# One-hots of edge counts stored with the blocks innermost

### What does this kernel compute?

```
# three times, with mean over incoming edges
deg   = segment_sum(ones, dst)
neigh = segment_sum(h[src], dst) / max(deg, 1)
h     = h @ Ws_self[l] + neigh @ Ws_neigh[l] + bs[l]     # relu but for the last
x     = layernorm(x + h)
# then once
edge  = f(h_s[src], h_v[src], edge_attr, edge_weight)    # messages
agg   = segment_sum(edge, dst)
out   = layernorm(x + products(agg))
```

### What was edited?

The two one-hot buffers are kept as [value, block] where they were [block, value], with 26 columns for 25 blocks (the last column is set to 1000 and matches nothing). The table they are compared with is spread out once, in bf16, with each number repeated 26 times. The columns of codes are padded to 26 for each tile. PE picks one block out of a buffer, every 26th bf16 value, for both its stationary and its moving operand. The table shares its space with buffers that are used later, so the first load of the payload rows is issued after the wait for the places.

```diff
+COLS = BLOCKS + 1
-    scat_row = sb("scat_row", [P, 2, PIECE, PAY])
-    over_m = sb("over_m", [P, TILES, EXTRAS])
+    late_sb = sb("late", [P, 4096], F16)
+    hot_iota = Region(late_sb[:, :], 8192).take(P, [TN, COLS], BF16)
+    late = Region(late_sb[:, :], 8192)
+    scat_row = late.take(P, [2 * PIECE, PAY]).rearrange("p (a b) k -> p a b k", a=2)
+    over_m = late.take(P, [TILES, EXTRAS])
...
-    oh_b = [high.take(P, [BLOCKS, TN], BF16) for _ in range(2)]
-    oh_c = [high.take(P, [BLOCKS, CODES], BF16) for _ in range(2)]
+    oh_b = [high.take(P, [TN, COLS], BF16) for _ in range(2)]
+    oh_c = [high.take(P, [CODES, COLS], BF16) for _ in range(2)]
-    col_b = high.take(P, [GB, EP], BF16)
-    col_c = high.take(P, [GB, EP], BF16)
+    col_b = high.take(P, [TILES, COLS], BF16)
+    col_c_sb = sb("col_c", [P, TILES * COLS], BF16)
+    col_c = col_c_sb[:, :].rearrange("p (t a) -> p t a", a=COLS)
...
-            load_rows(0)
             pool.wait_ge(s_place, 1)
+            load_rows(0)
...
-                    last = pe.matmul(p_b[n % 2][0:TN, b * CODES:(b + 1) * CODES], oh_b[tb % 2][:, first + b, :], oh_c[tb % 2][:, first + b, :], start=True, stop=True)
+                    last = pe.matmul(p_b[n % 2][0:TN, b * CODES:(b + 1) * CODES], oh_b[tb % 2][:, :, first + b], oh_c[tb % 2][:, :, first + b], start=True, stop=True)
...
+                for col in (col_b, col_c):
+                    dve.memset(col[:, :, BLOCKS:COLS], 1000.0)
+                ch.link(dve.tensor_copy(hot_iota, node_iota[:, :].unsqueeze(2).broadcast_to([P, TN, COLS])))
...
-                dve.tensor_tensor(oh_b[tb % 2], col_b.rearrange("p g e -> p (g e)")[:, tb * BLOCKS:(tb + 1) * BLOCKS].unsqueeze(2).broadcast_to([P, BLOCKS, TN]),
-                                  node_iota[:, :].unsqueeze(1).broadcast_to([P, BLOCKS, TN]), ALU.is_equal).then_inc(s_ohb, 1)
+                dve.tensor_tensor(oh_b[tb % 2], col_b[:, tb, :].unsqueeze(1).broadcast_to([P, TN, COLS]), hot_iota, ALU.is_equal).then_inc(s_ohb, 1)
...
-                dve.tensor_tensor(oh_c[tb % 2], col_c.rearrange("p g e -> p (g e)")[:, tb * BLOCKS:(tb + 1) * BLOCKS].unsqueeze(2).broadcast_to([P, BLOCKS, CODES]),
-                                  node_iota[:, :].unsqueeze(1).broadcast_to([P, BLOCKS, CODES]), ALU.is_equal).then_inc(s_ohc, 1)
+                dve.tensor_tensor(oh_c[tb % 2], col_c[:, tb, :].unsqueeze(1).broadcast_to([P, CODES, COLS]), hot_iota, ALU.is_equal).then_inc(s_ohc, 1)
```

More of the change, by code:

```diff
@@ L163, in gnn_kernel @@
     zero_row = sb("zero_row", [P, BINS])
-    scat_row = sb("scat_row", [P, 2, PIECE, PAY])
-    over_m = sb("over_m", [P, TILES, EXTRAS])
+    late_sb = sb("late", [P, 4096], F16)
[3 more added lines that the diff above has]
+    over_m = late.take(P, [TILES, EXTRAS])
+    tile_m = late.take(1, [EXTRAS, TILES])
     steps = sb("steps", [P, EXTRAS])
@@ L168, in gnn_kernel @@
     more_end = sb("more_end", [P, TILES])
-    tile_m = sb("tile_m", [1, EXTRAS, TILES])
     tile_f = sb("tile_f", [1, EXTRAS])
@@ L761, in load_rows @@
                 pool.dma_start(scat_row[:, k % 2, :, :], rows[:, k * PIECE:(k + 1) * PIECE, :]).then_inc(s_pay[k % 2], 16)
+            pool.wait_ge(s_place, 1)
             load_rows(0)
-            pool.wait_ge(s_place, 1)
             pool.wait_ge(s_fill, 16 * TILES)
@@ L1181, in columns @@
                 for b, col in enumerate((col_b, col_c)):
-                    act.activation(col[:, 0:GB - 1, :], p_b[b][:, 0:(GB - 1) * EP].rearrange("p (g e) -> p g e", e=EP), ACT.Copy).then_inc(s_cols, 1)
+                    act.activation(col[:, 0:TILES - TILES // GB, 0:BLOCKS], p_b[b][:, 0:(GB - 1) * EP].rearrange("p (t a) -> p t a", a=BLOCKS), ACT.Copy).then_inc(s_cols, 1)
                 act.wait_ge(s_ctp[1], 1)
                 for b, col in enumerate((col_b, col_c)):
-                    act.activation(col[:, GB - 1, :], p_b[0][:, b * P:b * P + EP], ACT.Copy).then_inc(s_cols, 1)
+                    act.activation(col[:, TILES - TILES // GB:TILES, 0:BLOCKS], p_b[0][:, b * P:b * P + EP].rearrange("p (t a) -> p t a", a=BLOCKS), ACT.Copy).then_inc(s_cols, 1)
             transposed(0, ACT.Copy)
```

### What did one profiled run look like?

The page is one execution under the profiler, slowest core; times in us unless marked ns, Lnnn a source line. Parts: engine busy times, 40 slices in busy tenths (PEclk is TensorE's granted clock), DMA queues, the critical chain, the costliest instruction groups (busy, mean ns, idle before and its releaser), DMA issues.

```text
span 2151.1 us, 23694 instructions
## 1 busy us (share of the span) xinstructions
PE 1930.5 (90%) x8445; PEld 1230.8 (57%) x8445; DVE 1285.5 (60%) x1981; ACT 596.0 (28%) x1380; POOL 1076.0 (50%) x1054
## 2 busy tenths in 40 slices
PE   6788879999999999999999989999857788888886
PEld 3344445555555555555555556666536567776775
DVE  4878869768873333333333344554325678888785
ACT  1354532200000000000000000110124566666763
POOL 4000000000018878888888864078877777666660
PEclk9899989999999999999999989999878899999997
DMA  4134334322223323323222245344533343332330
GB/s 136 60 144 157 138 142 166 132 94 83 82 83 103 101 91 109 100 90 95 90 91 91 66 136 183 131 160 178 179 117 92 100 111 93 100 93 83 97 89 19
DMA packets 106497, 236.97 MB, mean 110 GB/s; under 512 B 21066, under 2 KB 47497, under 8 KB 106376
## 3 DMA queue, kind: packets, MB, share of 16 engines
q1 hardware_dynamic: 71800, 175.92, 23.6%
q0 software_dynamic: 34576, 59.48, 10.3%
HBM read 161.52 MB, written 73.79 MB: 109 GB/s over the span
## 4 chain that ended last, share of the span: by engine, by line
PE 56%; DVE 14%; POOL 12%; DMA 10%; issue 5%; ACT 1%; SPq 1%; DVEq 0%; POOLq 0%; ACTq 0%
PE low L1046 26%; PE mid L890 16%; POOL sort L813 8%; PE low L1080 6%; DMA adj<-table 5%; POOL table L783 3%; DMA abuf<-adj 2%; PE mid L1058 2%; DVE table L1468 1%; DVE table L1474 1%; DMA st_in<-states 1%; PE top L985 1%; DVE abuf L1483 1%; PE low L1095 1%; PE mid L860 1%
## 5 line engine op out<-in xcount | busy, mean ns | idle before, releaser
L1046 PE MATMUL low<-table,abuf 125*125 125x512 f16 x3750 | 856.1, 384 | 0.0
L1046 PEld LDWEIGHTS low<-table,abuf 125*125 125x125 bf16 x3750 | 510.9, 138 | 301.4 <-issue 38.5
L890 PE MATMUL mid<-wbuf,h_t 128*125 128x512 f32 x1200 | 565.8, 608 | 2.3 <-issue 1.6
L778 POOL DMA_INDIRECT by_src<-scat_row,sort x416 | 478.9, 1151 | 126.1 <-issue 118.5
L783 POOL DMA_INDIRECT table<-msg_table,wbuf x300 | 317.4, 1058 | 137.3 <-issue 83.2
L1080 PE MATMUL low<-table,wbuf 128*125 128x256 f32 x900 | 256.0, 443 | 107.0 <-DVE table L1771 107.0
L890 PEld LDWEIGHTS mid<-wbuf,h_t 128*125 128x125 f32 x1200 | 216.5, 191 | 206.6 <-issue 198.8
L770 POOL TENSOR_TENSOR scat_row<-scat_row 128x64 f32<-128x64 f32 x26 | 20.5, 788 | 589.3 <-DVE sort L1645 588.8
L1080 PEld LDWEIGHTS low<-table,wbuf 128*125 128x125 f32 x900 | 195.9, 221 | 156.2 <-DVE table L1771 118.3
L1483 DVE TENSOR_TENSOR abuf<-abuf,row_scale 125x3125 bf16<-125x3125 bf16 (+3 forms) x84 | 256.7, 3061 | 28.2 <-DMA abuf<-adj 28.2
L1532 DVE SCALAR_TENSOR_TENSOR y<-low,inv_deg,st_in 125x512 f32<-125x512 f32 x75 | 56.3, 750 | 331.8 <-PE low L1046 270.4
(11 more groups left out here) (208 smaller groups left out, 1682.7 us busy)
## 6 DMA issues: line engine op xcount, KB each, us to landing
abuf<-adj SPq DMA_DIRECT2D x75, 762.9 KB
adj<-table SPq DMA_DIRECT2D x25, 762.9 KB
states<-st_out SPq DMA_DIRECT2D x75, 250.0 KB
st_in<-states SPq DMA_DIRECT2D x75, 250.0 KB
early_rows<-sort POOLq DMA_DIRECT2D x25, 384.0 KB, 4.6
table<-early_rows SPq DMA_DIRECT2D x25, 384.0 KB, 7.3
by_src<-scat_row,sort POOLq DMA_INDIRECT x416, 3.3
by_src<-blank SPq DMA_DIRECT2D x25, 252.0 KB, 7.6
```

The source lines that it names most:

```text
L778: pool.indirect_dma_start(out=by_src, out_offset=bass.IndirectOffsetOnAxis(ap=place_i[:, k * PIECE + j:k * PIECE + j + 1], axis=0), in_=sc ...
L890: last = pe.matmul(to[0:TN, :], h_t[i % 2][:, k, :], weights[l % 2][:, a, k, :], start=k == 0, stop=k == KC - 1)
L1046: last = pe.matmul(p_agg[k % 2][0:TN, :], a_tile[k % 3][:, a, :], table[ps % 2][0:TN, a, h, :], start=a == 0 and h == 0, stop=a == TILES - ...
```

### How long did it take before?

| | |
|---|---|
| time, median of 3 | 2147.66 us (2146.58 to 2155.93) |
| the profiled execution: time, span | 2152.94 us, 2151.1 us |
| PE busy | 1930.5 us (90%) |
| DVE busy | 1285.5 us (60%) |
| DVE one-hots, L1468 and L1474 | 25 each, 3406 and 3408 ns (median) |
| stretch 74 to 120 us: PE, DVE busy | 42.02, 42.25 of 46 us |
| stretch 165 to 246 us: PE, DVE busy | 68.99, 67.33 of 81 us |
| stretch 266 to 394 us: PE, DVE busy | 112.50, 107.05 of 128 us |
| ACT evictions (L1177) waiting for a store of `adj`, 74 to 246 us | 42.4 us, 13 times |
| share of the chain of waits between 70 and 410 us | stores of `adj` 30.4%, PE products L890 12.6%, DVE L1468 and L1474 7.8% each |

### Faster or slower?

New time over old: 1.0227, so slower.

| | before | after |
|---|---|---|
| time, median | 2149.75 us (8 runs) | 2199.23 us (8 runs) |
| ratio, 95% interval | | 1.0227 (1.0213 to 1.0241) |
| span of the profiled execution | 2151.1 us | 2194.7 us |
| PE busy | 1930.5 us | 2009.9 us |
| DVE busy | 1285.5 us | 1212.6 us |

The account below looks back on a forecast made before the run. DVE, PE and stores of finished tiles take turns leading the tile builds in the first 400 us. 2147.7 us less 10 for DVE's gain plus 8 for PE's steps gives about 2146 us, range 2131 to 2165.

Parts of the forecast that it names:

- if it grows by half: PE's 0.07 us block, read in 52-byte steps, grows by half: 0.9 us more a tile, about 8 us added.
- the strongest way to the other side: Tile builds: block doubles to 0.14 us, PE needs 10.9 us a tile, eight evictions stretch by 1.75 us: about 2160 us.
- The gain of DVE: One-hots of the tile builds: 3.3 us less DVE work a tile, 82 us in all, about 10 us reaching the end.
- the first three tiles: DVE-led tiles ahead of the first chained store fall from 10.15 us to PE's 9.1 us: 3 us gained.
- two one-hots between stores: One-hots at 187.40 and 220.86 us delay the next store; PE then leads, some 2.7 us each: 5 us gained.
- the aggregations with a build: First tiles of the aggregation, PE nearly full at 112.5 of 128 us: 2 us gained.
- slack: Later first load of the rows costs nothing, as POOL idles before the early gathers.

Follow-up runs that it names:

- DVE's part alone: The kernel after, but PE reads each block as 125 neighbouring bf16 values of the same buffers: 2148.7 us beside 2152.88 us, ratio 0.9986.

### Why was the prediction wrong?

**The main cause of the outcome.** PE reads each block of the one-hots (125 values, one pair of stationary and moving operand) in steps of 52 bytes for both operands, and a block rose from 0.07 to 0.235 us. Over 625 blocks that is 103 us of PE work in a stretch where PE had only 40.4 us idle of 354. With such steps alone (50 bytes), DVE's work left as it was, the kernel took 2200.22 us beside 2152.88 us, the whole of the loss. With DVE's part alone and PE reading neighbours it took 2148.7 us beside the same.

**The step that failed: the price of a block, "if it grows by half".** The prediction named PE's reads as the cost that the change adds, but no row had their price at such a step, and it guessed. With a block at half as much again, a tile was to take 0.9 us more, about 8 us in all; even the strongest way to the other side only doubled a block to 0.14 us and reached 2160 us. A block grew 3.4 times, which adds 4.1 us to each tile. "SBUF — State Buffer" of the Trainium skill, in "Door 1: The DMA port swizzle", describes 16-byte lines, at least two accesses in each for full bandwidth, and a penalty at every new line. The runs agree in kind: 0.07 us a block between neighbours, 0.115 us at 8 bytes, 0.225 us at 16, 0.235 us at 52. They differ at 8 bytes, where two values share a line and a block still takes 0.045 us more; the measurement decides. And eight bf16 values, which the same passage gives as how far one can stride for free, is the step of 16 bytes that costs nearly all.

**The path: who leads once a block costs that much.** The forecast let stores of finished tiles keep part of the chain of waits, and its way to the other side stretched the evictions between eight of them. With the measured 4.1 us that way of adding gives an estimated 33 us for the eight, still short of what was seen. In fact PE leads every tile: a node tile took it 13.2 us, the stores left the chain, and PE was busy for all of the 402.6 us from 74 us to the end of the builds. That is also why 103 us of new work cost only 48.4 us by the end of the builds: 40.4 us of it went into waits that PE had before, and for the rest, some 14 us, PE's other work took less time. A higher granted clock is the likely reason, which was not tested.

**The gain of DVE: size of the work right, worth too large.** The one-hots did fall by nearly half, 3.41 to 1.85 us, which saved 78 us of DVE's work, close to the 82 us forecast. Of that, 10 us were to reach the end. DVE's part alone brought 2.4 us by the end of the builds in the traces, and a ratio of 0.9986 with an interval that holds 1. The forecast gave 3 us to the first three tiles, which DVE had led at 10.15 us each. Their stores did start 0.8, 1.7 and 1.4 us earlier (94.14, 104.24 and 114.89 us, where before 94.94, 105.98 and 116.25), but the store of the fourth started 1.6 us later (129.14 against 127.51): a wait for a store now led from the first tile on. Stores of `adj` hold 30.5% of the chain between 70 and 460 us, and ACT waits 44.4 us for stores between 74 and 246 us, against 42.4 before. The 5 us that two one-hots between stores were to give did not come through either: the wait for the loaded state ends at 324.1 us against 324.8 us before. The other 1.7 us came from the aggregations with a build. With DVE's part alone each of four in a row took 19.55 to 19.6 us, led by PE; before, the four took 19.6, 19.55, 20.2 and 20.65 us, as DVE's own round of 20.65 us came to lead. The forecast had 2 us for these.

**The later first load of the payload rows.** The forecast gave it slack, and no cost shows at the end. With DVE's part alone POOL, once it may go on, waits 2.5 us for this load, and its first indirect transfer starts at 634.5 us where it was 633.6. Yet the message part starts 3.6 us earlier (1574.1 against 1577.7 us), and the kernel is not slower. The same holds for the making of the spread table (3.53 us at 8.9 us, while the first gathers run).

### What carries over to other kernels?

A layout is read by someone: before turning it round to double DVE's rate, work out what PE then reads. In this kernel 78 us saved on DVE came with 103 us added to PE, and PE was the fuller engine. For these bf16 operands of PE part of the price was there at steps of 8 bytes and nearly all at 16, and one operand in steps was nearly as bad as two (0.21 and 0.22 us a block against 0.235). And an engine that leads the chain by 1 us a tile over the next one gives no more than that 1 us when made twice as fast, and here less, where a store took the lead.

### What did the runs show of the hardware that was not expected?

The clock probably gave some of the loss back. Before, the four longest waits of PE for an eviction held up by a store (4.7, 4.4, 6.1 and 3.6 us, ending at 143.1, 178.8, 294.3 and 309.3 us) each had a stretch at a lower granted clock behind them, and so had two of 1.9 us (ending at 212.0 and 245.4 us). It is no rule for every wait: after one of 2.5 us that ended at 118.6 us and one of 2.0 us that ended at 268.6 us the granted clock stayed at 1.00 (118 to 126 and 268 to 276 us). Windows of the kernel before (start and end, length, busy us of PE, PEld, DVE, ACT, POOL, then the granted clock, DMA share, GB/s): a stretch that ends with a long wait, and the one that follows it.

```profile
127.00:142.00 15.00, 10.19 (x47) 4.79 (x46) 13.74 (x12) 5.75 (x9) 0.00 (x0) 0.96 0.51 179
142.00:148.00 6.00, 4.94 (x17) 2.65 (x18) 2.26 (x7) 2.83 (x4) 0.00 (x0) 0.53 0.33 132
```

At 0.53, near the lower level of 1.2 GHz, a product took 1.81 us in place of 0.86 to 0.91 us (143.75 and 145.98 us in the chain of before):

```profile
143.75 1.81 PE mid L890 x2
...
145.98 1.81 PE mid L890 x2
```

After the change PE never waits while tiles are built, and the granted clock there is 1.00 against 0.95. PE's busy time from 74 us to the end of the builds rose from 313.6 to 402.6 us, by 89 us, though the blocks took 103 us more; so the rest of PE's work took some 14 us less. The mean clock gives an estimate of the same size: 0.95 over 354 us is some 35 us at the lower level, in which the work would take up to 18 us longer than at the upper one. That the clock is the cause of those 14 us is argued from these rows and was not tested alone.
